# Self attention: the scaling of a finished image spread over the next image's key tiles, and four staging slots for turned positions in the norm ahead of it

### Which function is being tuned?

```python
def _ln_t(v, eps=1e-5):
    m = jnp.mean(v, axis=-1, keepdims=True)
    s = jnp.var(v, axis=-1, keepdims=True)
    return (v - m) / jnp.sqrt(s + eps)

def _L3_attn_ref(x):
    scores = jnp.einsum('bsd,btd->bst', x, x)
    attn_weights = jax.nn.softmax(scores, axis=-1)
    return jnp.einsum('bst,btd->bsd', attn_weights, x)

t = t + _L3_attn_ref(_ln_t(t))
```

### What was edited?

In the norm, `z` gets four slots in place of two, each with a semaphore of its own for its store; the PSUM tile that the turned positions come from keeps two. In `finish`, POOL waits ahead of each of its 14 operations for a tile of the next image: ahead of the multiplication for chunk c until the scores of 3c + 3 tiles of the first lot are done, and ahead of the addition for 3c + 4. The operations, their sizes and their order stay.

```diff
-        z = sb1("z", [TILE, 2, 4, PARTS, C], FP32R)
+        ZSLOTS = norm.SLOTS
+        z = sb1("z", [TILE, ZSLOTS, 4, PARTS, C], FP32R)
...
-        z_stored = [sem1(f"z_stored{u}") for u in range(2)]
+        z_stored = [sem1(f"z_stored{u}") for u in range(ZSLOTS)]
...
             def high(i, u):
                 act.wait_ge(turned, i + 1)
-                if not (isinstance(i, int) and i < 2):
-                    act.wait_ge(z_stored[u], 8 * (i - u))
-                nc.scalar.activation(z[:, u, :, 0, :], turned_ps[:, u, :, :], ACT.Copy).then_inc(z_hi_out, 1)
-            norm.scalar_steps(act, high)
+                if not (isinstance(i, int) and i < ZSLOTS):
+                    act.wait_ge(z_stored[u], 16 // ZSLOTS * (i - u))
+                nc.scalar.activation(z[:, u, :, 0, :], turned_ps[:, u % 2, :, :], ACT.Copy).then_inc(z_hi_out, 1)
+            norm.scalar_steps(act, high, ZSLOTS)
...
-                nc.vector.tensor_tensor(z[:, u, :, 1, :], turned_ps[:, u, :, :], z[:, u, :, 0, :].bitcast(FP32),
+                nc.vector.tensor_tensor(z[:, u, :, 1, :], turned_ps[:, u % 2, :, :], z[:, u, :, 0, :].bitcast(FP32),
                                         ALU.subtract).then_inc(z_out, 1)
-            norm.vector_steps(dve, ((turned, 1), (zt_out, 1)), z_low, more=zt_low)
+            norm.vector_steps(dve, ((turned, 1), (zt_out, 1)), z_low, more=zt_low, slots=ZSLOTS)
...
-            pipelined(sp, CHUNKS, [(0, store_z)])
-            for u in range(2):
-                sp.wait_ge(z_stored[u], 16 * (CHUNKS // 2))
+            pipelined(sp, CHUNKS, [(0, store_z)], ZSLOTS)
+            for u in range(ZSLOTS):
+                sp.wait_ge(z_stored[u], 16 * (CHUNKS // ZSLOTS))
...
             for c in range(CPI):
                 loads = (4, 3)[c % 2]
+                pool.wait_ge(scores_done, before(b + 1, 0) + (3 * c + 3) * LOTS[0][1])
                 pool.wait_ge(inverse_in[c % 2], 16 * (b * loads + c // 2 + 1))
                 cols = slice(c * CHUNK, (c + 1) * CHUNK)
                 nc.gpsimd.tensor_tensor(raw[:, cols], raw[:, cols], inverse_row[:, c % 2, :], ALU.mult)\
                     .then_inc(scaled, 1)
                 pool.wait_ge(scaled, b * CPI + c + 1)
+                pool.wait_ge(scores_done, before(b + 1, 0) + (3 * c + 4) * LOTS[0][1])
                 at = resid[:, bass.ds(b * N + c * CHUNK, CHUNK)]
                 nc.gpsimd.tensor_tensor(at, at, raw[:, cols], ALU.add).then_inc(added, 1)
```

### What did one profiled run look like?

One profiled execution on the slowest core, in us unless ns is written; L12 is line 12 of the kernel. 1 busy time (PEld: TensorE's weight loads), 2 busy tenths in 40 slices (PEclk: granted clock), 3 DMA queues, 4 the chain that ended last, 5 costly groups with the idle time before them and its releaser, 6 DMA issues. The chain is left out here.

```text
span 3147.0 us, 60845 instructions
## 1 busy us (share of the span) xinstructions
PE 2840.3 (90%) x15930; PEld 2039.1 (65%) x15930; DVE 2270.8 (72%) x7001; ACT 1763.0 (56%) x4108; POOL 784.0 (25%) x882
## 2 busy tenths in 40 slices
PE   6799998699999999998888777789999999999897
PEld 4477775355555555455775554379888888888646
DVE  4599995588787878366775523778888888888653
ACT  2499993355555555355446521755555555555474
POOL 5388882022333232211330100300020010200100
PEclk9899999799999999999999898999999999999898
DMA  8622224401010100030110172521222222212102
GB/s 238 198 67 67 67 67 124 128 17 31 16 33 18 33 12 18 8 84 18 37 36 9 55 277 103 144 68 55 69 68 59 72 60 58 78 51 62 39 0 82
DMA packets 270062, 214.31 MB, mean 68 GB/s; under 512 B 54126, under 2 KB 246917, under 8 KB 268034
## 3 DMA queue, kind: packets, MB, share of 16 engines
q1 hardware_dynamic: 265378, 195.05, 20.9%
q0 software_dynamic: 4560, 17.79, 2.1%
HBM read 130.06 MB, written 67.33 MB: 63 GB/s over the span
## 5 line engine op out<-in xcount | busy, mean ns | idle before, releaser
L2413 ACT ACTIVATE self_whole<-self_score_ps,self_shift 128x448 f32<-128x448 f32 (+1 forms) x700 | 445.2, 636 | 390.3 <-PE self_score_ps L2335 352.5
L927 PE MATMUL chan_out_ps<-chan_probs,chan_scaled 128*128 128x448 f32 (+1 forms) x1400 | 644.6, 544 | 10.8 <-ACT chan_part L991 9.6
L2354 PE MATMUL self_out_ps<-self_probs,self_key 128*128 128x448 f32 (+1 forms) x2100 | 550.3, 371 | 14.5 <-DVE self_probs L2456 14.1
L2335 PE MATMUL self_score_ps<-self_zt,self_key_t 128*128 128x448 f32 (+1 forms) x2100 | 550.9, 371 | 11.6 <-DMA self_key_t<-self_zt 11.6
L948 DVE TENSOR_SCALAR_CACHE_REDUCE chan_probs<-chan_score_ps 128x448 f32<-128x448 f32 (+1 forms) x700 | 426.9, 621 | 152.8 <-PE chan_score_ps L916 137.4
L916 PE MATMUL chan_score_ps<-chan_g_row,chan_f_cols 96*128 96x448 f32 (+1 forms) x700 | 493.2, 712 | 20.5 <-DMA chan_values<-hh_scratch 17.1
L2456 DVE TENSOR_TENSOR self_probs<-self_whole,self_probs 128x448 fp32r<-128x448 f32 (+1 forms) x700 | 456.6, 652 | 23.9
L2354 PEld LDWEIGHTS self_out_ps<-self_probs,self_key 128*128 128x128 f32 (+1 forms) x2100 | 393.3, 189 | 64.1 <-DVE self_probs L2456 18.4
L2335 PEld LDWEIGHTS self_score_ps<-self_zt,self_key_t 128*128 128x128 f32 x2100 | 394.3, 190 | 57.7 <-issue 21.9
L985 ACT ACTIVATE chan_probs<-chan_probs,chan_neg_max 128x3136 f32<-128x3136 f32 (+1 forms) x100 | 291.0, 2910 | 206.6 <-DVE chan_neg_max L955 206.6
L2454 DVE CAST self_probs<-self_whole 128x448 fp32r<-128x448 f32 (+1 forms) x700 | 294.8, 421 | 116.0 <-ACT self_whole L2413 100.8
(11 more groups left out here) (326 smaller groups left out, 4353.2 us busy)
## 6 DMA issues: line engine op xcount, KB each, us to landing
expert_mlp_w<-in_weight SPq DMA_DIRECT2D x32, 1024.0 KB, 9.6
self_key_t<-self_zt SPq DMA_DIRECT2D x192, 128.0 KB, 2.2
self_key<-self_z SPq DMA_DIRECT2D x192, 128.0 KB
window_values<-window_strip SPq DMA_DIRECT2D x112, 150.0 KB
self_z<-self_in_z SPq DMA_DIRECT2D x28, 448.0 KB
window_strip<-window_v POOLq DMA_DIRECT2D x16, 630.0 KB, 7.3
sparse_values<-sparse_v SPq DMA_DIRECT2D x108, 64.0 KB, 1.8
resid<-in_x SPq DMA_DIRECT2D x4, 1568.0 KB, 15.3
```

The source lines that it names most:

```text
L927: mm = nc.tensor.matmul(out_ps[:, n % 2, 0:CHUNK], scaled[0:rows_of(t), u, m, :], probs[0:rows_of(t), u, m, c * CHUNK:(c + 1) * CHUNK], st ...
L2335: mm = nc.tensor.matmul(score_ps[:, c, 0:CHUNK], key_t[:, u, k, :], zt[:, q, bass.ds(b * N + (c0 + c) * CHUNK, CHUNK)], start=(x == 0), st ...
L2354: mm = nc.tensor.matmul(out_ps[:, c, 0:CHUNK], key[0:rows, u, k, :], probs[0:rows, u, q, c, :], start=(first and x == 0), stop=(last and x ...
L2413: nc.scalar.activation(whole[0:rows, c, :], score_ps[0:rows, c, 0:CHUNK], ACT.Exp, bias=shift[0:rows, 0:1], accum_out=sums[0:rows, u, c:c ...
```

### How long did it take before?

| | before |
|---|---|
| time, median of 3 runs | 3151.21 us (3139.04 to 3153.03) |
| profiled execution | 3148.86 us, span 3147.0 us, mean granted TensorE clock 0.959 |
| PE busy | 2840.3 us, 90% |
| DVE (VectorE) busy | 2270.8 us, 72% |
| ACT (ScalarE) busy | 1763.0 us, 56% |
| POOL (GpSimd) busy | 784.0 us, 25% |
| scores of this attention (L2335) | 2100 matmuls, 550.9 us |
| products of this attention (L2354) | 2100 matmuls, 550.3 us |
| exponential (L2413, ACT) | 700, 445.2 us, 636 ns each |
| cast (L2454, DVE) | 700, 294.8 us, 421 ns each |
| subtraction (L2456, DVE) | 700, 456.6 us, 652 ns each |

### What happened to the run time?

The kernel now needs 0.98% less time.

The changed kernel takes 3117.48 us, median of 5 runs (3110.61 to 3125.49), against 3149.09 us for the kernel before in the same comparison: a ratio of 0.9902, 95% interval 0.9885 to 0.9919, or 31.6 us less. The profiled execution of the changed kernel has a span of 3115.7 us, 31.3 us under the 3147.0 us of before.

The account below looks back on a forecast made before the run. The prediction took TensorE to bound the attention, but VectorE, held up by POOL, during a finish. Attention 21 us plus norm 6 us gave 27 us, 3151 - 27 = 3124 us, between 3113 and 3137, with 0.86 for faster.

Parts of the forecast that it names:

- VectorE is the engine that the block starves, and TensorE the one that pays: Attention, during a finish: VectorE is busy 21.18 of 22 us, TensorE makes only 68 matmuls, worth 13.8 us; 8.2 us lost.
- TensorE runs a tile ahead with its scores: Attention: TensorE's scores are a tile ahead of its products, so a single delay of VectorE should stay hidden.
- Spread hold-ups stay hidden: Attention, spread finish: about 0.8 us per POOL operation falls into VectorE's slack of 0.16 us a chunk; 21 of 24 us return.
- The loss of 24 us in three images: Attention: each finish inside the next image costs 8.2 us by its window, 7.8 by whole images; three put 24 us at stake.
- The norm, 6 us by a third of the waits for the store: Norm: extra slots remove ScalarE's 19.7 us wait for z's store; with VectorE nearly full, a third counts, 6 us.
- The other side: Attention, strongest counter-case: scattered delays reach TensorE 42 times about 0.8 us, 34 us of stalls, ending at about 3155 us.

### Why was the prediction right, and which of its terms were too small?

The main cause: before the change POOL did the 14 operations that finish an image back to back beside the next image's first tiles, and while POOL works on operands in SBUF, VectorE's casts and subtractions are held up, about 0.9 us for each operation (they were busy 751.4 us in all before, and 713.4 us with the 42 operations of three finishes cut to one column). VectorE feeds TensorE, has 13% of slack (it is busy 38.18 of 44 us where POOL is silent), and a block of 14 uses up the lead that TensorE has. Spread out, the same hold-ups fall into slack. Put off by 50 us but still one block, the finish left the attention at 895.7 us, so it is the block and not its place that costs. With the change the attention went from 896.3 to 868.3 us by this, 28.0 us, against 31.6 us between the medians; the four staging slots took 7.4 us from the norm.

**VectorE is the engine that the block starves, and TensorE the one that pays: right.** In the kernel before, the 22 us of the first finish by groups:

```profile
L2456 DVE TENSOR_TENSOR self_probs<-self_whole,self_probs 128x448 fp32r<-128x448 f32 x9 | 11.9, 1317 | 0.3
L2354 PE MATMUL self_out_ps<-self_probs,self_key 128*128 128x448 f32 x34 | 10.9, 429 | 4.6 <-DVE self_probs L2456 4.6
L2454 DVE CAST self_probs<-self_whole 128x448 fp32r<-128x448 f32 x10 | 10.4, 1036 | 0.7 <-ACT self_whole L2413 0.7
```

The subtraction takes 1317 ns on average and the cast 1036 ns, where with POOL's operations cut to one column they take 626 and 394 ns over the whole attention. PE's 68 matmuls in this stretch are worth 13.8 us at the full pace of 216 in 44 us. The 8.2 us that are missing from the 22 are 4.6 us of waiting for the subtraction and 3.6 us of slower matmuls. Most of these 3.6 us come with a lower clock (stretch, busy us and count of PE, PEld, DVE, ACT and POOL, granted clock, DMA):

```profile
2284.00:2296.00 12.00, 9.44 (x45) 7.75 (x44) 11.31 (x13) 5.38 (x15) 10.85 (x11) 1.00 0.41 110
2296.00:2306.00 10.00, 7.94 (x25) 6.07 (x24) 9.86 (x10) 2.62 (x9) 9.23 (x9) 0.72 0.26 76
2304.00:2306.00 2.00, 2.00 (x7) 1.78 (x6) 2.00 (x3) 0.02 (x1) 1.91 (x2) 0.50 0.00 0
```

The 25 matmuls from 2296 us on are worth 5.1 us and were busy 7.94, which is 2.8 us more, at a granted clock of 0.72. The clock was 1.00 until about 2300 us, when PE had waited for VectorE five times since 2290 us, and 0.50, the level of 1.2 GHz, from about 2301 to 2307 us. With the finish spread it stays at 1.00.

How VectorE was held up, and how that reached PE, shows on the timeline of the kernel before (start, length, engine, instruction; lines between them left out):

```profile
2284.05 0.62 DVE L2456 TENSOR_TENSOR self_probs<-self_whole,self_probs 128x448 fp32r<-128x448 f32 x1
...
2287.52 0.77 PE L2354 MATMUL self_out_ps<-self_probs,self_key 128*128 128x448 f32 x3
2287.57 1.56 DVE L2454 CAST self_probs<-self_whole 128x448 fp32r<-128x448 f32 x1
2287.71 1.17 POOL L2285 TENSOR_TENSOR self_raw<-self_raw,self_inverse_wide 128x448 f32<-128x448 f32 x1
...
2289.17 1.46 DVE L2456 TENSOR_TENSOR self_probs<-self_whole,self_probs 128x448 fp32r<-128x448 f32 x1
...
2290.68 0.88 PE L2354 MATMUL self_out_ps<-self_probs,self_key 128*128 128x448 f32 x3 [0.56 <-DVE self_probs L2456]
```

The product at 2290.68 us waited for the subtraction that ended at 2290.63. Counted back from it, the product at 2287.52 belongs to the subtraction that ended at 2284.67 us, 2.9 us earlier. The prediction's step was that TensorE runs a tile ahead with its scores, which is four chunks or 4.9 us. By this count, an estimate, 2.9 us of them are left behind VectorE's subtraction; that is the lead that a block uses up, and it is more than one hold-up or two.

The Trainium skill, SBUF — State Buffer, section "SBUF: two separate sides", says of the port pair that VectorE and GpSimd share that whoever starts first has it for the whole instruction while the other "fully blocks"; it holds this for VectorE's two-port modes and, against a GpSimd instruction that reads SBUF, for VectorE instructions with two operands in SBUF. For one that begins behind POOL the trace agrees: the subtraction of 1.46 us that began at 2286.18 us, while a POOL operation ran from 2285.98 to 2287.17 us, ended 0.47 us behind POOL's end, where a subtraction alone takes 0.63 us. By the recorded starts the first doesn't always win, though: the cast at 2287.57 us began 0.14 us ahead of POOL's operation and was held up to 1.56 us all the same.

**Spread hold-ups stay hidden: right, and more fully than said.** The prediction kept 3 of 24 us as a remainder. With the operations cut to one column, which takes the hold-ups away altogether, the attention took 868.0 us, and 868.3 us with them spread. With the two operations of a chunk back to back and a pause of three tiles behind them it took 866.8 us. So the remainder is nil within the scatter of these stretches, and VectorE catches up from about 1.7 us at a time as well as from 0.9.

**The loss of 24 us in three images: the mechanism right, the size low.** The three images with a finish in them took 28.5 us less after the change: 7.7, 9.2 and 11.6 us. The sum took the first image's loss (8.2 us by the block, 7.8 by the whole image) for all three. Windows over each of the three blocks and the end of the lower clock behind it, kernel before:

```profile
2284.00:2310.00 26.00, 21.39 (x85) 17.45 (x84) 25.04 (x31) 10.16 (x28) 20.08 (x19) 0.87 0.32 90
2510.00:2536.00 26.00, 21.13 (x89) 16.68 (x88) 24.87 (x30) 10.67 (x30) 19.93 (x19) 0.93 0.36 98
2737.00:2763.00 26.00, 21.02 (x82) 16.46 (x81) 25.00 (x28) 9.86 (x28) 20.11 (x19) 0.87 0.32 90
```

At the full pace of 216 in 44 us these 85, 89 and 82 matmuls are worth 17.3, 18.1 and 16.7 us, so the blocks cost 8.7, 7.9 and 9.3 us, 26 us in all. The other 2 to 3 us aren't the blocks'. Behind the third block the kernel before makes fewer matmuls than the kernel with the four slots alone, which finishes in the same block, in the same stretch of that image, with TensorE busy throughout, no work on POOL and the full clock in both (kernel before first):

```profile
2764.00:2946.00 182.00, 182.00 (x878) 163.97 (x877) 153.09 (x340) 106.49 (x294) 0.00 (x0) 1.00 0.21 60
2760.00:2942.00 182.00, 182.00 (x891) 166.24 (x890) 155.43 (x344) 108.05 (x299) 0.00 (x0) 1.00 0.21 61
```

13 matmuls are 2.6 us; what sets this slightly different pace stays open, and as both have their finish in a block, it isn't the finish. With the four slots alone the three images took 670.1 us with their blocks, 4.9 us less than in the kernel before and 23.6 us more than in the changed kernel. So the loss by blocks is some 24 to 26 us.

**The norm, 6 us by a third of the waits for the store: right, a little low.** It gave 7.4 us in the changed kernel, and 7.1 us with the four slots alone, against the kernel before, whose 100.3 us are the shortest of four profiles with two slots (up to 102.4 us); the three profiles with four slots have 92.6 to 93.2 us, so the slots are worth 7 to 9 us. The wait of ScalarE for the store of z (19.7 us) is gone, and VectorE, busy 51.98 of 56 us, is now the limit, as the prediction guessed. Who waited in the changed kernel's norm, from 1984 to 2037 us:

```profile
PEld self_in_turned_ps L2118 <- DVE self_in_z L2154: 8.8, 9, 1.0
PE self_in_turned_ps L2118 <- DVE self_in_z L2154: 5.8, 19, 0.4
ACT self_in_z L2141 <- PE self_in_turned_ps L2118: 5.0, 19, 0.3
```

The turned tile in PSUM kept its two slots, so TensorE waits for VectorE to read them, and a chunk takes 2.72 us (POOL's copies of the positions start at 2016.65 and 2019.37 us) in place of about 2.95 (19 of them in 56 us).

**The other side, scattered hold-ups that reach TensorE 42 times for 34 us in all: ruled out** by the 487 matmuls in the 100 us of a spread finish, where the full pace gives 491, and by the equal attention without wide operations.

**The sum.** 27 us were forecast and 31.6 us measured. The two changed stages gave 7.4 + 28.0 = 35.4 us in the profiles, where 6 + 21 were forecast; 5.6 us of scatter ahead of them went the other way, and 1.5 us came off behind them. Of the miss in the attention, 3 us are the remainder that didn't come, 2 us the cost of the blocks, and some 3 us the scatter in pace, which is luck and not foresight.

### What carries over to other kernels?

Work on POOL that reads SBUF beside a busy VectorE wasn't free here, but its price depended on how it was dealt out: compare the hold-up of one operation with the lead of the engine that VectorE feeds and with VectorE's slack until the next. Here 0.9 or 1.7 us at a time cost nothing, and 14 operations in a row cost 8 us or more, wherever in the image they stood. VectorE's busy time doesn't tell the two apart (751.4 us before, 748.9 after); the wait of the engine behind it and the number of matmuls in the stretch do.

### What did the runs show of the hardware that was not expected?

A part of what the first block cost was no waiting but a lower TensorE clock: 4.6 us of waits for VectorE came with 2.8 us of slower matmuls, and at 0.50 from about 2301 to 2307 us the clock stayed low while PE was busy for all of 2304 to 2307 us. Not every block had it, and the cost was about as high without. In the kernel with the four slots alone the first block had a full clock and more waiting, 6.2 us:

```profile
2282.00:2308.00 26.00, 19.78 (x88) 15.60 (x87) 25.04 (x31) 10.36 (x29) 20.12 (x19) 1.00 0.33 94
```

Its 88 matmuls are worth 17.9 of the 26 us, so 8.1 us were lost. And dealing the POOL operations out singly didn't make them much cheaper to VectorE: 0.85 us each against 0.90.
